# Walsh-Hadamard thresholding in PSUM, with half sums, and the width transform's low part between threshold subtraction and soft result

### What does this kernel compute?

```python
f = fwht(fwht(x, axis=-1), axis=-2)            # x: [16, 64, 256, 256]
f = jnp.einsum('oc,bchw->bohw', Wq, f)         # quaternion 1x1 convolution
f = jnp.sign(f) * jnp.maximum(jnp.abs(f) - T, 0.0)   # T: [256, 256]
y = ifwht(ifwht(f, axis=-1), axis=-2)
return y + x
```

### What does the change do?

The 256-long Hadamard matrix becomes one 128x128 block, and each inverse transform gets its last butterfly outside the product: along the height ahead of it, by GpSimd (`butterfly_f`, for the last step VectorE), and between the halves of the other axis behind it, by ScalarE's copy of the first half (`first_t`) and two VectorE operations. The inverse products are now plain fp32. The threshold is subtracted by VectorE in the PSUM slot itself, where ScalarE has put the absolute value; Sign comes ahead of Abs, and the slot is free when the soft result is out. VectorE's low part of `along_w` lies between the subtraction and the soft result. ScalarE copies the rows of the next step into `gathered`, so that `fwd_w` reads contiguous 128x128 blocks, except in step 0.

```diff
         along_w = sb("along_w", [P, 2, UNIT], FP32R)
-        freq = sb("freq", [P, 2, UNIT], FP32R)
-        along_h = sb("along_h", [P, 2, UNIT], FP32R)
-        over = sb("over", [P, 2, UNIT])
+        gathered = sb("gathered", [P, 2, 2 * 2, P])
         sign = sb("sign", [P, 2, UNIT], BF16)
+        soft = sb("soft", [P, 2, 2, W])
+        freq = sb("freq", [P, 2, 2, 2, W])
+        first_t = sb("first_t", [P, 2, H])
+        along_h = sb("along_h", [P, 2, 2, H])
...
+        def butterfly_f(engine, b, i):
+            engine.wait_ge(*in_soft(b, i))
+            if b * STEPS + i >= 2:
+                engine.wait_ge(*(in_psum(b, "inv_h", i - 2) if i >= 2 else in_psum(b - 1, "inv_h", STEPS - 2 + i)))
+            for s, op in enumerate((ALU.add, ALU.subtract)):
+                engine.tensor_tensor(freq[:, i % 2, s], soft[:, :, 0], soft[:, :, 1], op).then_inc(freq_made, 1)
...
# TensorE, fwd_w
+                        else:
+                            pe.wait_ge(step_gathered, b * (STEPS - 1) + i)
...
-                                    mm = pe.matmul(psum[:, bank + o, at:at + P], mixed[:, 2 * t + f, 2 * i + o, :],
-                                                   k["wht_full"][:, 0, 0:P], start=True, stop=True)
+                                    rows_of = mixed[:, 2 * t + f, o, :] if i == 0 else gathered[:, o, 2 * t + f, :]
+                                    mm = pe.matmul(psum[:, bank + o, at:at + P], rows_of, k["wht_full"][:, :],
+                                                   start=True, stop=True)
# TensorE, inv_h
-                        pe.wait_ge(soft_split, b * STEPS + i + 1)
+                        pe.wait_ge(freq_made, 2 * (b * STEPS + i) + 2)
                         for o in range(2):
                             for t in range(2):
-                                for f in range(2):
-                                    for part in range(2):
-                                        at = 512 * o + W * f + P * t
-                                        mm = pe.matmul(psum[:, bank + o, H * t:H * t + H],
-                                                       freq[:, part, at:at + P], k["wht"][:, f, :],
-                                                       start=(f + part == 0), stop=(f + part == 2))
...
+                                for s in range(2):
+                                    mm = pe.matmul(psum[:, bank + o, H * t + P * s:H * t + P * s + P],
+                                                   freq[:, i % 2, s, o, P * t:P * t + P], k["wht_full"][:, :],
+                                                   start=True, stop=True)
# TensorE, inv_w
+                        pe.wait_ge(*in_sbuf(b, "inv_h", i))
...
-                                for t in range(2):
-                                    for part in range(2):
-                                        at = 512 * o + H * t
-                                        mm = pe.matmul(psum[:, bank + o, W * r:W * r + W],
-                                                       along_h[:, part, at + r:at + H:2], k["wht"][:, t, :],
-                                                       start=(t + part == 0), stop=(t + part == 2))
+                                for s in range(2):
+                                    mm = pe.matmul(psum[:, bank + o, W * r + P * s:W * r + P * s + P],
+                                                   along_h[:, s, o, r::2], k["wht_full"][:, :],
+                                                   start=True, stop=True)
# ScalarE, one step
-                        act.activation(freq[:, 0, :], over[:, i % 2, :], ACT.Copy).then_inc(soft_high, 1)
...
-                        act.activation(over[:, i % 2, :], psum_of("fwd_h"), ACT.Abs).then_inc(abs_made, 1)
+                            act.wait_ge(*in_soft(b, i - 2))
+                        act.activation(sign[:, i % 2, :], psum_of("fwd_h"), ACT.Sign)
+                        act.activation(psum_of("fwd_h"), psum_of("fwd_h"), ACT.Abs).then_inc(abs_made, 1)
                     if step < STEPS:
                         act.wait_ge(*in_psum(b, "fwd_w", step))
                         act.activation(along_w[:, 0, :], psum_of("fwd_w"), ACT.Copy).then_inc(along_w_high, 1)
-                    if 1 <= step <= STEPS:
-                        act.activation(sign[:, (step - 1) % 2, :], psum_of("fwd_h"), ACT.Sign
-                                       ).then_inc(copied[SLOT_OF["fwd_h"]], 1)
+                        if step + 1 < STEPS:
+                            act.activation(gathered.rearrange("p o m r -> p m o r"),
+                                           mixed[:, :, 2 * step + 2:2 * step + 4, :], ACT.Copy
+                                           ).then_inc(step_gathered, 1)
...
+                        act.wait_ge(*in_psum(b, "inv_h", i))
+                        if i >= 1:
+                            act.wait_ge(*in_sbuf(b, "inv_h", i - 1))
+                        act.activation(first_t[:, :, :], halves_of("inv_h")[:, :, 0], ACT.Copy).then_inc(first_t_made, 1)
# GpSimd
-                            pool.tensor_tensor(both, both, k["thr"][:, :].unsqueeze(1).broadcast_to([P, 2, 2 * W]),
-                                               ALU.subtract).then_inc(over_made, 1)
+                for i in range(STEPS - 1):
+                    butterfly_f(pool, b, i)
# VectorE, one step
-                        dve.tensor_tensor(freq[:, 1, :], over[:, i % 2, :], freq[:, 0, :].bitcast(FP32),
-                                          ALU.subtract).then_inc(soft_split, 1)
+                        dve.wait_ge(abs_made, b * STEPS + i + 1)
+                        over = psum_of("fwd_h").rearrange("p (o q) -> p o q", o=2)
+                        dve.tensor_tensor(over, over, k["thr"][:, :].unsqueeze(1).broadcast_to([P, 2, 2 * W]),
+                                          ALU.subtract).then_inc(over_made, 1)
...
+                            dve.wait_ge(freq_made, 2 * (b * STEPS + i))
+                        dve.wait_ge(over_made, b * STEPS + i + 1)
+                        dve.scalar_tensor_tensor(soft.rearrange("p o f w -> p (o f w)"), psum_of("fwd_h"), 0.0,
+                                                 sign[:, i % 2, :], ALU.max, ALU.mult
+                                                 ).then_inc(copied[SLOT_OF["fwd_h"]], 1)
...
+                        dve.wait_ge(first_t_made, b * STEPS + i + 1)
+                        second = halves_of("inv_h")[:, :, 1]
+                        dve.tensor_tensor(along_h[:, 0], first_t[:, :, :], second, ALU.add)
+                        dve.tensor_tensor(along_h[:, 1], first_t[:, :, :], second, ALU.subtract
+                                          ).then_inc(copied[SLOT_OF["inv_h"]], 1)
```

More of the change, by code:

```diff
@@ L166, in modes @@
         loads = [
-            (mix_sign[:, :], a["k_mix_sign"]), (t["wht_full"][:, :, :], a["k_wht"]),
+            (mix_sign[:, :], a["k_mix_sign"]), (t["wht_full"][:, :], a["k_wht"]),
             (t["group"][:, :], a["k_group"]), (inv_w[P - NY:, :], a["k_inv_w"]), (t["inv_h"][:, :], a["k_inv_h"]),
@@ L361, in make_constants @@
                                   ).then_inc(const_made, 1)
-                dve.tensor_copy(t["wht"][:, :, :], t["wht_full"][:, :, :])
+                dve.tensor_copy(t["wht"][:, :], t["wht_full"][:, :])
                 for n in range(X_BUFS - SHARED):
@@ L457, in images @@
             t.rearrange("p (f r w) -> p f r w", f=2, w=W)
-            for t in (over[:, 0], over[:, 1], sign.rearrange("p s q -> p (s q)").bitcast(FP32))]
+            for t in (gathered.rearrange("p o m r -> p (o m r)"), sign.rearrange("p s q -> p (s q)").bitcast(FP32),
+                      soft.rearrange("p o f w -> p (o f w)"))]
         parts = resid[:, 1, 0:2 * ROW_UNITS * 6].rearrange("p (u s) -> p u s", s=6)
@@ L478, in images @@
         along_w_high = sem("along_w_high")
-        abs_made, over_made, last_over_made = sem("abs_made"), sem("over_made"), sem("last_over_made")
-        soft_made, soft_high, soft_split = sem("soft_made"), sem("soft_high"), sem("soft_split")
-        first_inv_h, along_h_high, first_along_h = sem("first_inv_h"), sem("along_h_high"), sem("first_along_h")
+        step_gathered = sem("step_gathered")
+        abs_made, over_made, freq_made = sem("abs_made"), sem("over_made"), sem("freq_made")
+        first_t_made = sem("first_t_made")
         r_in = [sem(f"resid_in{n}") for n in range(2)]
@@ L535, in psum_of, with halves_of, in_soft @@
             return slot_cols(SLOT_OF[kind])
+        def halves_of(kind):
+            return psum_of(kind).rearrange("p (o t h) -> p o t h", o=2, t=2)
+        def in_soft(b, i):
+            return in_sbuf(b, "fwd_h", i)
+        def butterfly_f(engine, b, i):
[4 more added lines that the diff above has]
+                engine.tensor_tensor(freq[:, i % 2, s], soft[:, :, 0], soft[:, :, 1], op).then_inc(freq_made, 1)
         def load_kept(sp, b):
@@ L610, in _ @@
                     elif b + 1 < batch and s == STEPS - 1:
```

(61 more changed lines are left out.)

### Where does the old version spend its time?

The page is one execution under the profiler, slowest core; times in us unless marked ns, Lnnn a source line. Parts: engine busy times, 40 slices in busy tenths (PEclk is TensorE's granted clock), DMA queues, the critical chain, the costliest instruction groups (busy, mean ns, idle before and its releaser), DMA issues.

```text
span 1149.3 us, 18480 instructions; the slowest of 8 cores (1136.6 to 1149.3 us)
## 1 busy us (share of the span) xinstructions
PE 983.3 (86%) x7876; PEld 846.9 (74%) x7876; DVE 601.3 (52%) x778; ACT 573.8 (50%) x699; POOL 197.0 (17%) x82
## 2 busy tenths in 40 slices
PE   3778803569969979999999999997997999999997
PEld 1333303456549979999999996556996999999997
DVE  0211111325545546676767687444564667676767
ACT  0212201227657635556666565557653556665654
POOL 0000111000000003223232343000001322323231
PEclk9999957779987877889999999998786889999999
DMA  8999999859969931333343457995981233334334
GB/s 227 293 273 269 235 203 198 174 119 205 207 139 233 246 107 58 127 110 135 126 139 124 136 158 185 209 206 141 238 225 36 94 128 116 138 124 135 127 132 147
DMA packets 87809, 190.28 MB, mean 166 GB/s; under 512 B 11152, under 2 KB 14640, under 8 KB 85680
## 3 DMA queue, kind: packets, MB, share of 16 engines
q1 hardware_dynamic: 77376, 170.87, 54.3%
q0 software_dynamic: 4224, 16.78, 7.4%
q10 hardware_dynamic: 6128, 1.45, 0.7%
HBM read 120.64 MB, written 68.44 MB: 165 GB/s over the span
## 4 chain that ended last, share of the span: by engine, by line
PE 55%; DMA 12%; ACT 5%; DVE 5%; issue 1%; SPq 1%; ACTq 0%; DVEq 0%
PE psum L711 19%; PE psum L745 10%; PE psum L729 10%; DMA normed<-image 6%; PE psum L718 6%; PE psum L661 6%; DMA over<-x 4%; ACT image L757 3%; PE psum L632 3%; PE psum L699 2%; DMA sign<-x 1%; ACT image L805 1%; DVE along_w L960 1%; ACT along_w L825 1%; DVE resid L987 1%
## 5 line engine op out<-in xcount | busy, mean ns | idle before, releaser
L863 POOL TENSOR_TENSOR over<-over,thr 128x1024 f32<-128x1024 f32 x62 | 164.9, 2660 | 730.9 <-ACT over L821 730.9
L711 PEld LDWEIGHTS psum<-wht_full,image 128*128 128x128 f32 x1024 | 231.5, 311 | 7.8 <-issue 4.6
L711 PE MATMUL psum<-wht_full,image 128*128 128x128 f32 x1024 | 229.2, 382 | 4.2 <-DVE image L944 4.2
L960 DVE TENSOR_TENSOR along_w<-psum,along_w 128x1024 fp32r<-128x1024 f32 x64 | 78.4, 1224 | 171.0 <-ACT along_w L825 171.0
L699 PE MATMUL psum<-mix,image 128*128 128x128 f32 x1024 | 144.2, 316 | 11.7 <-DVE image L944 6.6
L699 PEld LDWEIGHTS psum<-mix,image 128*128 128x128 f32 x1024 | 142.7, 230 | 12.9 <-DVE image L944 7.7
L745 PE MATMUL psum<-wht,along_h 128*128 128x256 f32 x1024 | 144.6, 296 | 7.0 <-DVE along_h L1000 7.0
L745 PEld LDWEIGHTS psum<-wht,along_h 128*128 128x128 f32 x1024 | 133.9, 205 | 8.4 <-DVE resid L987 6.7
L729 PE MATMUL psum<-wht,freq 128*128 128x256 f32 x1024 | 137.0, 289 | 0.0
L729 PEld LDWEIGHTS psum<-wht,freq 128*128 128x128 f32 x1024 | 131.3, 198 | 0.5 <-issue 0.4
L825 ACT ACTIVATE along_w<-psum 128x1024 fp32r<-128x1024 f32 x64 | 65.7, 1027 | 130.3 <-PE psum L711 130.3
(11 more groups left out here) (70 smaller groups left out, 1022.5 us busy)
## 6 DMA issues: line engine op xcount, KB each, us to landing
image<-x SPq DMA_DIRECT2D x16, 2048.0 KB, 28.1
resid<-normed SPq DMA_DIRECT2D x63, 512.0 KB, 3.7
y<-resid SPq DMA_DIRECT2D x63, 512.0 KB, 2.8
normed<-image SPq DMA_DIRECT2D x24, 1024.0 KB, 10.4
xin<-x SPq DMA_DIRECT2D x80, 256.0 KB, 7.3
image<-w_re POOLq DMA_DIRECT2D x4, 2048.0 KB, 21.0
image<-w_im POOLq DMA_DIRECT2D x4, 2048.0 KB, 22.5
over<-x SPq DMA_DIRECT2D x32, 256.0 KB, 7.4
```

Source lines behind the costliest of these rows:

```text
L711: mm = pe.matmul(psum[:, bank + o, at:at + P], mixed[:, 2 * t + f, 2 * i + o, :], k["wht_full"][:, 0, 0:P], start=True, stop=True)
L863: pool.tensor_tensor(both, both, k["thr"][:, :].unsqueeze(1).broadcast_to([P, 2, 2 * W]), ALU.subtract).then_inc(over_made, 1)
L960: dve.tensor_tensor(along_w[:, 1, :], psum_of("fwd_w"), along_w[:, 0, :].bitcast(FP32), ALU.subtract).then_inc(copied[slot], 1)
```

### What were the times without the change?

| | |
|---|---|
| time, median of 3 runs | 1147.47 us (1140.44 to 1157.46) |
| span of the profiled execution, slowest core | 1149.3 us (cores 1136.6 to 1149.3) |
| TensorE matmul busy | 983.3 us, 86% |
| VectorE busy | 601.3 us, 52% |
| ScalarE busy | 573.8 us, 50% |
| GpSimd busy | 197.0 us, 17% |
| GpSimd's threshold subtraction, 128x1024 (L863) | 2.66 us each |
| mean granted TensorE clock, 560 to 660 us and 740 to 880 us | 1.00 and 0.83 |

### What was predicted before the run?

TensorE bounds the kernel before, a 7.2 us loop through the height transform's PSUM slot after; a step falls by about 0.95 us, 64 give 61: 1147.5 - 61 + 2 is about 1088 us, range 1070 to 1120.

### Did it help?

The kernel now needs 6.5% less time.

| | before | after |
|---|---|---|
| time, median of 4 runs each | 1147.33 us (1140.44 to 1157.46) | 1072.59 us (1067.01 to 1078.02) |
| ratio, with its 95% interval | | 0.9346 (0.9281 to 0.9410) |
| span of the profiled execution, slowest core | 1149.3 us | 1067.4 us |
| TensorE matmul busy | 983.3 us | 866.9 us |
| ScalarE busy | 573.8 us | 594.5 us |

The kernel is 6.5% faster.

The account below looks back on a forecast made before the run.

Parts of the forecast that it names:

- TensorE bounds the kernel in the steps: In the 64 channel-pair steps before the change, TensorE's four transforms follow without a gap, one step every 8.15 us.
- The width transform falls to about 1.9 us: Forward width transform on TensorE: from 3.56 to about 1.9 us at full clock with a contiguous stationary operand.
- The inverse transforms stay at about 1.9 us: Two inverse transforms on TensorE, 2.18 and 2.04 us before: eight full-precision products each instead of sixteen rounded, about 1.9 us.
- A new loop through the height transform's PSUM slot becomes the bound, above TensorE's 6.7 us: The height transform's PSUM slot is held until the soft result; this loop, 7.2 us, exceeds TensorE's 6.7 us a step.
- The loop is 6.9 us, with handovers 7.2: Height transform 1.10, Sign 1.02, Abs 1.02, threshold 1.22, width low part 1.22, soft result 1.28: 6.9 us, with handovers 7.2.
- ScalarE's work falls from 5.3 to 4.7 us: ScalarE's own work in each step: falls from 5.3 to 4.7 us, while VectorE's stays at some 6.3 us.
- GpSimd's half sums have a slack of over 4 us and stay off the loop: GpSimd's two half sums in each step: about 2.7 to 3.3 us, slack over 4 us, off the loop.
- 2 us are lost at the ends: Outside the steady steps: two first steps still read the strided operand and each image's drain lengthens, 2 us back.
- Where the clock is lower, TensorE and not the loop bounds, and the gain is about the same: Stretches at lower clock: TensorE bounds both before and after the change, with about the same gain.
- The strongest counter-argument: VectorE and ScalarE slower with PSUM as source and target, handovers 0.2 us each: loop 8.1, time 1145 us; within 2%: 0.10.

### Why was the prediction right?

The prediction was 1088 us, within 1070 to 1120, faster by over 2% with a chance of 0.87. Measured were 1072.59 us, 0.9346 times the time before. The range held narrowly: its lower end is 2.6 us away, and two of the four executions, 1067.01 and 1069.31 us, lie below it. The cause and the new bound were forecast rightly, the size of the gain was forecast too small. The main cause of the gain is that the full-precision product of the forward width transform reads its stationary operand contiguously. With that copy alone taken out of the changed kernel the time was 1161.52 us, 1.0062 times that of the kernel before; with that copy alone put into the kernel before it was 0.9474 times, against 0.9346 for the whole change. The half sums, the threshold in PSUM and the order of the low part brought nothing without that copy; with it they are worth 1.3%.

- "TensorE bounds the kernel in the steps": right. It ran without a gap in steps of 8.15 us, so that time taken from its longest part came out at the end.
- "The width transform falls to about 1.9 us": right, 3.56 to 1.95 us. The channel mix, with the same eight 128x128 fp32 products and a contiguous operand, was the right row to read it from. The weight load fell from 311 to 199 ns. The page "SBUF — State Buffer" of the Trainium skill (section "Door 1: The DMA port swizzle") tells of 16-byte lines in SBUF, with a penalty when each access goes to another line. The trace agrees, with 311 against 199 ns for a 1 KB stride against none, and so do the inverse width products, whose operand has a stride of 8 bytes and loads in 198 ns.
- "The inverse transforms stay at about 1.9 us": right, 2.05 and 1.95 us for eight fp32 products of 128 columns, where sixteen fp32r ones of 256 columns had taken 2.18 and 2.04. Halving the products' size and going back to plain fp32 brought TensorE nearly nothing.
- "A new loop through the height transform's PSUM slot becomes the bound, above TensorE's 6.7 us": right in kind; TensorE's own need is 6.49 us. The height transform's weight load waited 0.28 us in each step for the soft result. With Sign left out of the loop the step fell from 6.76 to 6.49 us and this idle time went away.
- "The loop is 6.9 us, with handovers 7.2": mis-sized, and this term moved the forecast most, by some 28 us (64 steps of 7.2 instead of 6.76). The loop is 6.76 us. From start to start it is 1.24 (height transform), 0.92 (Sign), 1.05 (Abs), 1.14 (subtraction), 1.14 (low part) and 1.27 us (soft result to the next transform). The durations of neighbours on one engine overlap by 0.08 to 0.10 us, which the sum of durations does not see, and a handover to another engine costs next to nothing beyond the duration, 0.03 to 0.05 us. So 0.3 us of handovers should not have been added, and 0.14 us comes off the 6.9.
- "ScalarE's work falls from 5.3 to 4.7 us": missed. It rose to 5.7 us, since the strided copy takes 2.02 and not 1.05 us: the stride's cost moved there from TensorE. It cost nothing, because ScalarE still waits in each step, 0.70 us for the height transform and 0.66 us for the inverse one. In the kernel before, which has more work on ScalarE, the same copy made it 94% busy.
- "GpSimd's half sums have a slack of over 4 us and stay off the loop": they stay off it, but with less room. The two take 2.52 us, and in the step read after the change the second one is out 2.2 us ahead of the product that reads it. GpSimd is idle for 4.2 us in a step, but that is not its slack.
- "2 us are lost at the ends": too little, the profile has some 6 us outside the steps, in the drain of each image above all. In the last one TensorE waits 3.24 us for VectorE, to which the two half sums of the last step have been added there, and had waited 2.37 us before. Besides, the first two distances between height transforms are 8.05 and 8.99 us on the slowest core, where the kernel before had 7.61 and 7.91.
- "Where the clock is lower, TensorE and not the loop bounds, and the gain is about the same": supported by two variants, while the profile of the changed kernel has no such stretch. In that of before, 12 of the 16 images begin with seven or eight steps of 8.72 to 8.82 us instead of 8.15, at a granted clock of 0.81. In the changed kernel with the soft result moved ahead of the low part, six images begin with some ten steps of 7.45 us at the same 0.81, with TensorE busy throughout, and with Sign left out such steps take 7.45 us too. So a step gains 1.3 us there and 1.39 us at full clock. A stretch at the lower clock cost the kernel before some 4 to 5 us an image. The profiled execution of the changed kernel took 1069.31 us, with a mean clock of 0.923 to 0.935 on every core, while its executions of 1075.87 and 1078.02 us had cores at 0.903 to 0.909. That speaks for such stretches in the changed kernel too, in some executions. So the pair of profiles (-81.8 us) shows the gain somewhat too large, and the medians (-74.7 us) are the better measure.
- The strongest counter-argument, that operations with PSUM as source and target take longer, did not come true: Abs in place took 1.02 us, as Sign does, and the threshold subtraction in place 1.23 us, as long as the low part that writes SBUF.

### What carries over to other kernels?

When TensorE runs without gaps, look at the mean time of the weight loads of each line: two groups of the same shape with different means (in the kernel before 311 ns for the width transform and 230 for the channel mix) point to the layout of the stationary operand, and a copy on an engine with idle time can buy the difference. Such a copy needs room on its engine, for it pays the stride too: ScalarE took 2.02 us for it instead of 1.02. For a loop over several engines, add up the distances from start to start, not the durations with a handover on top, and put an independent operation between two dependent ones on VectorE: with the two made neighbours the step took 7.02 instead of 6.76 us.

### What did the runs show of the hardware?

- ScalarE copied 128x1024 fp32 elements in 1.02 us from PSUM and 1.05 us from SBUF when they lay side by side, and in 2.02 us from SBUF at a 1 KB stride. The weight load of a 128x128 fp32 block was 199 and 311 ns in the same two cases.
- A VectorE operation with both inputs in SBUF took 3.31 instead of 1.22 us when it began 0.16 us after a GpSimd operation that reads SBUF; when VectorE's began first, it took 1.22 us and GpSimd's 3.1 to 3.5 instead of 2.4 to 2.5.
- A dependent VectorE operation began 1.33 us after the start of the one just ahead of it, an independent one after 1.14 us (128x1024 elements).
- An image's first seven to ten steps ran at a granted clock of 0.81 in some images and not in others, and TensorE's idle time does not order the kernels. It was so in 12 of 16 images before and in 4 with the contiguous copy taken out of the changed kernel, both without idle time; in 10 with Sign left out, also without; in 6 with the soft result moved ahead of the low part, 0.39 us idle a step; in 4 with the copy alone in the kernel before; and in none in the profile of the changed kernel, 0.28 us. This is one profile each, and what decides it stays open.
